# A two-layer graph network: both layers in one program, without the barrier between them

**Trace summary.** The page is one execution under the profiler, slowest core; times in us unless marked ns, Lnnn a source line. Parts: engine busy times, 40 slices in busy tenths (PEclk is TensorE's granted clock), DMA queues, the critical chain, the costliest instruction groups (busy, mean ns, idle before and its releaser), DMA issues. The chain is left out here.

```text
span 2068.4 us, 27939 instructions
## 1 busy us (share of the span) xinstructions
PE 1997.2 (97%) x8926; PEld 1615.4 (78%) x8926; DVE 1249.7 (60%) x2575; ACT 923.9 (45%) x1555; POOL 366.3 (18%) x322
## 2 busy tenths in 40 slices
PE   5899999999999999999999999999999993999999
PEld 3588888888888888888888888888888882888887
DVE  8555555555555555555555555555555535899996
ACT  3443443443434434434434344344343433777773
POOL 5201011011011010110110101101101103555551
PEclk8899999999999999999999999999999996999999
DMA  5202102022022020120220210202202205355553
GB/s 204 75 8 67 47 26 66 15 54 67 6 68 67 6 68 24 49 63 7 67 68 7 67 46 27 67 15 54 68 8 67 67 1 135 109 180 170 150 178 104
DMA packets 45989, 136.70 MB, mean 66 GB/s; under 512 B 8142, under 2 KB 8158, under 8 KB 38091
## 3 DMA queue, kind: packets, MB, share of 16 engines
q1 hardware_dynamic: 36205, 114.82, 19.3%
q0 software_dynamic: 9600, 20.59, 3.8%
q10 hardware_dynamic: 42, 0.02, 0.0%
HBM read 103.98 MB, written 42.43 MB: 71 GB/s over the span
## 5 line engine op out<-in xcount | busy, mean ns | idle before, releaser
L823 DVE TENSOR_TENSOR hid_lo<-hid_bank,hid_hi 128x500 fp32r<-128x500 f32 x240 | 162.9, 679 | 398.5 <-ACT hid_hi L737 256.2
L225 PE MATMUL out_bank<-w_hi,hid_lo 128*125 128x512 f32 x960 | 379.5, 395 | 0.0
L224 PE MATMUL out_bank<-w_lo,hid_hi 128*125 128x512 f32 x960 | 378.5, 394 | 0.0
L223 PE MATMUL hid_bank<-g_hi,w_hi 128*128 128x500 f32 x960 | 378.3, 394 | 0.0
L223 PE MATMUL out_bank<-w_hi,hid_hi 128*125 128x512 f32 x960 | 377.8, 394 | 0.0
L224 PE MATMUL hid_bank<-g_lo,w_hi 128*128 128x500 f32 x960 | 374.0, 390 | 0.0
L225 PE MATMUL hid_bank<-g_hi,w_lo 128*128 128x500 f32 x960 | 372.7, 388 | 0.0
L728 ACT ACTIVATE g_hi<-sum_bank 128x500 fp32r<-128x500 f32 x240 | 140.7, 588 | 327.3 <-DVE sum_bank L814 327.3
L734 ACT ACTIVATE hid_bank<-hid_bank,b_col 128x500 f32<-128x500 f32 x240 | 155.6, 648 | 239.0 <-PE hid_bank L225 238.8
L684 POOL COPY index<-slots_sb 128x1 int32 (+1 forms) x60 | 12.6, 210 | 1282.4 <-DVE rows_xr L143 1282.1
L814 DVE TENSOR_TENSOR sum_bank<-sum_bank,ht 128x500 f32<-128x500 f32 x240 | 152.5, 681 | 115.0 <-PE sum_bank L923 115.0
(11 more groups left out here) (172 smaller groups left out, 2848.3 us busy)
## 6 DMA issues: line engine op xcount, KB each, us to landing
mid<-res SPq DMA_DIRECT2D x20, 903.0 KB
res<-mid SPq DMA_DIRECT2D x20, 903.0 KB
h<-in_x SPq DMA_DIRECT2D x20, 896.0 KB
res<-in_x SPq DMA_DIRECT2D x20, 896.0 KB
out<-res SPq DMA_DIRECT2D x19, 896.0 KB
w_whole<-in_L_gnn_W SPq DMA_DIRECT2D x6, 1024.0 KB, 16.0
mid<-res SPq DMA_DIRECT2D x20, 104.8 KB
res<-mid SPq DMA_DIRECT2D x20, 104.8 KB
```

The costliest lines, as they stand in the source:

```text
L223: pe.matmul(bank, s_hi, m_hi, start=start, stop=False)
L224: pe.matmul(bank, s_hi, m_lo, start=False, stop=False)
L225: return pe.matmul(bank, s_lo, m_hi, start=False, stop=stop)
L823: dve.tensor_tensor(hid_lo[s % 2][:, :], hid_bank[s % 2][:, 0:BN], hid_hi[s % 2][:, :].bitcast(F32), ALU.subtract).then_inc(hid_ready, 1)
```

**Old kernel.**

- median of 3 runs: 2072.14 us (2067.15 to 2072.8)
- span of the profiled execution: 2068.4 us
- PE busy, whole span: 1997.2 us (97%)
- PE / DVE / ACT / POOL busy, 1775 to 2015 us: 240.00 / 231.14 / 173.19 / 127.09 us of 240
- ACT copy u_hi<-u_bank, mean: 587 ns
- DVE u_lo<-u_bank,u_hi, mean: 667 ns
- granted TensorE clock, 1700 to 1710, 1720 to 1740, 1900 to 2040 us: 1.00, 0.50, 1.00

**Computes.**

```python
# x: 10000 x 512 float32; 2500 edges src -> dst, sorted by dst, of 3 types
h = relu(layernorm(x))
out = h @ W_self + b_self                                  # layer 0
for r in range(3):
    agg = segment_sum(h[src] * (edge_type == r), dst)
    out = out + relu((h + agg) @ W1[r] + b1[r]) @ W2[r] + b2[r]
x = x + out

h = relu(layernorm(x))                                     # layer 1
# loops are added to the edges; dinv = rsqrt(degree)
g = segment_sum((h @ W_gcn)[src] * dinv[src] * dinv[dst], dst) + b_gcn
x = x + g @ W_dense + b_dense
```

**Change tried.** The second layer moves into the first layer's program block; the barrier is gone. Its row blocks (`res1`), gathered rows (`tiles1`) and indices lie over the first layer's weights, its split sums over `g_hi` and `g_lo`, and its sums in the first layer's PSUM banks. The transposes of a block start the PSUM accumulation to which the gathered rows are added, so the copy to `ht` and its addition are gone. In the last block of the first layer, the last four hidden steps are kept, and the second product over them is done by node group, so that each quarter is evicted and its statistics taken as it is done; the rows are stored by quarters, and scale and shift afterwards in a small store. GpSimd adds the bias in four instructions instead of one. The core of the diff:

```diff
+        layer1 = ExitStack()
+        with layer1:
+            res1 = [sb(f"res1_{i}", [P, J, XW], F32, layer1) for i in range(RES)]
+            tiles1 = [[sb(f"rows1_{i}_{n}", [128, k], dt, layer1) ...
         layer0 = ExitStack()
...
+            late_hi, late_lo = ([g[0][:, c, :] for c in range(KC)] for g in (g_hi, g_lo))
+            u_hi, u_lo = g_hi[1:], g_lo[1:]
+            u_bank = [*sum_bank, *hid_bank]
...
                 # SyncE
-                    sp.wait_ge(t_done, 2 * NB)
-                    sp.dma_start(h_wide[:, :, :].rearrange("p k n -> p (k n)"), fused_dram).then_inc(fused_in, 16)
-                    store(NB - 1)
+                    sp.wait_ge(self_done, NB)
+                    sp.dma_start(ws_whole[:, :, :].rearrange("p k n -> p (k n)"), fused_dram).then_inc(fused_in, 16)
...
+                    sp.wait_ge(z_done, STEPS * NB - KC)
+                    load1(0, 0)
+                    for j in range(J):
+                        sp.wait_ge(evacuated, J * NB + j + 1)
+                        for p0, p1 in PARTS:
+                            sp.dma_start(mid_blocks[NB - 1, p0:p1, j, 0:D], res[p0:p1, j, 0:D]).then_inc(stored_rows, 16)
+                    sp.wait_ge(outs.norm_ready, NB)
+                    sp.wait_ge(stored_rows, 32 * J)
...
+                            sp.dma_start(mid_blocks[NB - 1, p0:p1, :, D:XW], res[p0:p1, :, D:XW]).then_inc(stored, 16)
+                    sp.wait_ge(rows1[R - 1].gathered, 16)
+                    for i in range(1, RES):
+                        load1(i, i)
...
                 # GpSimd
+                    pool.wait_ge(c_done, J * (STEPS * NB + 2))
+                    for tile in (*rows1, more1.rows):
+                        pool.memset(tile.x[:, :], 0.0).then_inc(cleared1, 1)
+                    for w in range(TILES):
+                        pool.tensor_copy(index1[w][:, :], slot_src[:, w:w + 1]).then_inc(indexed1, 1)
+                    pool.wait_ge(cleared1, TILES + 1)
+                    pool.wait_ge(stored, 32 * NB)
+                    gather1(0, 0)
+                    gather1(1, 1)
+                    pool.wait_ge(bias_in, 16)
+                    add_bias(0, 0)
...
                 # ScalarE
+                    def summed1(b, place):
+                        for c in range(KC):
+                            if c < KC - 1:
+                                act.wait_ge(sum_done, (KC - 1) * b + c + 1)
+                            else:
+                                act.wait_ge(rows_used, R * (b + 1) + TILES)
+                            act.activation(u_hi[place % 2][:, c, :], u_bank[c][:, 0:BN], ACT.Copy).then_inc(u_high, 1)
...
+                    split1(0, 0)
+                    act.wait_ge(t_done1, KC)
+                    own1(1, 0, 1)
+                    summed1(0, 0)
+                    split1(0, 1)
+                    turns(act, body1)
...
                 # VectorE
+                    def evacuate_late(b):
+                        dve.wait_ge(biased, b + 1)
+                        for j in range(J):
+                            dve.wait_ge(c_done, J * (STEPS * b + STEPS - 2) + KC * (j + 1))
+                            dve.tensor_tensor(res[:, j, 0:D], res[:, j, 0:D], out_bank[j][0:P, :], ALU.add)\
+                                .then_inc(evacuated, 1)
+                            dve.wait_ge(evacuated, J * (b + 1) + j + 1)
+                            taken = outs.stats_on_vector(dve, j, res)
+                        return taken
...
+                    def body1(b, turn, i, left):
+                        evacuate1(b, i, (0,))
+                        if left > 1:
+                            summed1(b + 1, i + 1)
+                        if left > 2:
+                            split1(b + 2, turn, i + 2)
+                        evacuate1(b, i, range(1, J))
...
                 # TensorE
+                    def last(b):
+                        early(b)
+                        for s in range(STEPS - KC, STEPS):
+                            first(b, s)
+                        second(b, STEPS - KC - 1)
+                        pe.wait_ge(hid_ready, STEPS * (b + 1) + 2)
+                        for j in range(J):
+                            for s in range(STEPS - KC, STEPS):
+                                hi, lo = late_hi[s % KC], late_lo[s % KC]
+                                mm = split_product(pe, out_bank[j][0:P, :], (hi[:, j * P:(j + 1) * P], lo[:, j * P:(j + 1) * P]),
+                                                   (w2_hi[:, s, :], w2_lo[:, s, :]), False, s == STEPS - 1)
+                            mm.then_inc(c_done, KC)
+
+                    def aggregate1(b, turn, place):
+                        pe.wait_ge(h_ready1, J * (b + 1))
+                        for c in range(KC):
+                            if place:
+                                pe.wait_ge(u_ready, KC * (b - 1) + c + 1)
+                            for j in range(J):
+                                mm = pe.matmul(u_bank[c][:, j * P:(j + 1) * P], h[:, j, c * 128:(c + 1) * 128],
+                                               ident[0:P, 0:P], start=(j == 0), stop=False, is_transpose=True)
+                            mm.then_inc(t_done1, 1)
+                        for r in range(R):
+                            tile, n = tile_of(r, turn, place)
+                            pe.wait_ge(tile.ready, n + 1)
+                            for c in range(KC):
+                                mm = pe.matmul(u_bank[c][:, 0:BN], tile.xr[:, c * 128:(c + 1) * 128],
+                                               tile.select[:, :], start=False, stop=(r == R - 1))
...
+                    def body1(b, turn, i, left):
+                        pe.wait_ge(u_ready, KC * (b + 1))
+                        multiply(b, i, 0)
+                        if left > 1:
+                            aggregate1(b + 1, turn, i + 1)
+                        for j in range(1, J):
+                            multiply(b, i, j)
...
-                    transpose(0, True)
-                    aggregate(0, 0, 0)
-                    transpose(1)
-                    turns(pe, body)
+                    pe.wait_ge(fused_ready, 1)
+                    pe.wait_ge(evacuated, J * (NB + 1))
+                    aggregate1(0, 0, 0)
+                    turns(pe, body1)
```

More of the change, by code:

```diff
@@ L87, in build_program @@
         rounds_sb = sb("rounds_sb", [128, 1], I32)
+        RES, TURN, TILES = 4, 4, 2 * R
+        layer1 = ExitStack()
+        with layer1:
+            res1 = [sb(f"res1_{i}", [P, J, XW], F32, layer1) for i in range(RES)]
+            index1 = [sb(f"index1_{i}", [128, 1], I32, layer1) for i in range(TILES)]
+            tiles1 = [[sb(f"rows1_{i}_{n}", [128, k], dt, layer1)
+                       for n, k, dt in (("x", XW, F32), ("y", D, F32), ("xr", D, F32R), ("select", BN, F32R))]
+                      for i in range(TILES + 1)]
+            entry1 = sb("more1_entry", [128, 2], I32, layer1)
         layer0 = ExitStack()
@@ L102, in build_program, with __init__ @@
             LINKS = 6
-            def __init__(self, name, into, norm, share=None):
+            def __init__(self, name, into, norm, share=None, tiles=None):
                 self.norm = norm
@@ L107, in __init__ @@
                     self.x, self.y, self.xr, self.select, self.small = share.x, share.y, share.xr, share.select, share.small
+                elif tiles:
+                    self.x, self.y, self.xr, self.select = tiles
+                    self.small = None
                 else:
@@ L634, in build_program, with tile_of, turns @@
             sum_bank = [layer0.enter_context(nc.psum_tensor(f"sum_bank{i}", [128, 512], F32)) for i in range(2)]
-            fused_in, fused_high = sem("fused_in"), sem("fused_high")
+            late_hi, late_lo = ([g[0][:, c, :] for c in range(KC)] for g in (g_hi, g_lo))
+            u_hi, u_lo = g_hi[1:], g_lo[1:]
+            u_bank = [*sum_bank, *hid_bank]
+            rows1 = [Rows(f"rows1_{i}", layer0, False, tiles=tiles1[i]) for i in range(TILES)]
+            more1 = Rounds("more1", layer0, mid, Rows("more_rows1", layer0, False, tiles=tiles1[TILES]), entry1)
+            bias_in, cleared1 = sem("bias_in1"), sem("cleared1")
+            res_in1 = [sem(f"mid_in{i}") for i in range(RES)]
+            stored1 = [sem(f"out_stored{i}") for i in range(RES)]
+            indexed1, gathers1 = sem("indexed1"), sem("gathers1")
+            rows_used, sum_done = sem("rows_used1"), sem("sum_done1")
+            h_ready1, t_done1 = sem("h_ready1"), sem("t_done1")
+            u_high, u_ready = sem("u_high1"), sem("u_ready1")
+            out_done, evacuated1, biased1 = sem("out_done1"), sem("evacuated1"), sem("biased1")
+            def tile_of(r, turn, place):
+                return rows1[R * (place % 2) + r], TURN // 2 * turn + place // 2
+            def turns(engine, body):
+                with engine.Fori(0, NB // TURN - 1) as t:
+                    for i in range(TURN):
```

(143 more changed lines are left out.)

317 lines of the change are left out of this document (63 added, 254 removed).

**Effect.** Change in run time: -0.77%.

The changed kernel takes 2055.16 us (median of 4 runs, 2053.62 to 2056.36) against 2071.99 us before: ratio 0.9923, 95% interval 0.9909 to 0.9937, that is 13 to 19 us faster. The forecast was 2054 us, between 2046 and 2062.

The account below looks back on a forecast made before the run. TensorE was taken to bound both layers, its work unchanged. The passage gains 52.2 - 27.0 - 4.5 = 20.7 us, less about 2.5 us of low clock and 0.5 us of stall: 2054 us, between 2046 and 2062.

Parts of the forecast that it names:

- A block stays at 15.6 us: Second layer, steady stretch: TensorE's products, sums and transposes per block unchanged at 15.6 us; dropped additions and copies end no wait.
- The passage before is 52.2 us: Between the layers, kernel before: TensorE's last first-layer product ends at 1711.2 us, first second-layer product starts at 1763.4 us.
- Scale and shift ready 4 us after the last product: End of first layer: a quarter of evictions and statistics left, so scale and shift ready at about T+4, 5.5 us before.
- the third gather landed at 13.8 us: Between the layers: small store of 4 us, three gathers started 1.02 us apart, the third landing 3.4 us after its start.
- The load of block 1 takes 7.1 us: Second layer's start: after the third gather lands, ScalarE waits 7.1 us for block 1, then takes 2.93 us for its Relu.
- the 27 us forecast: Passage after the change: first second-layer product at T+27, counted from the end T of TensorE's last first-layer product.
- The load of block 1 is the last wait ahead of the first product: Second layer's start: ScalarE waits for block 1 and does its Relu ahead of block 0's copies, reaching T+23.9.
- Two and a half us go back to the low clock: Second layer's first products run at the low clock after the idle time, giving back about 2.5 us of the gain.
- half a us to a stall in the last block: First layer's last block: first products no longer alternate with the second ones, a stall costing 0.5 us.
- The strongest way to slower: Second layer: TensorE waits 1.5 us per block for transposes and sums; 19 blocks cost 28 us, 2083 us; slower 0.04.
- a forecast of 17.7 us: Net gain around the passage: 20.7 us, less about 2.5 us for the low clock and 0.5 us for a stall.

**Why the prediction was right, and where a step of it missed.**

The forecast was 2054 us, and 2055.16 us were measured. The gain lies where it was sought, in the passage from the start of the last first-layer product to the start of the first second-layer product, and not in the blocks. That the number came within 1.2 us is in part luck, as the sum at the end of this section shows.

**The main cause** is the single PSUM sum of the second layer, at the place where the pipeline starts. It takes the detour through ht (the copy of the transposes out of PSUM and its addition to the sums) off the way to the first second-layer product, and, with the order that goes with it, block 1's transposes and sums. With the one sum and its order put alone into the kernel before, barrier and all, the kernel took 2062.53 us, 9.0 us less (ratio 0.9957, interval 0.9941 to 0.9974), of the 16.8 us of the whole change. There the first product starts 3.2 us after ScalarE's Relu of block 1 ends; in the kernel before it was 19.1 us.

**What the rest is.** With the last block finished as before, the changed kernel took 2061.37 us, and its passage was 3.3 us longer (32.8 us for 29.5). With the second layer's start held until the first is stored, it took 2058.79 us, with a passage 2.8 us longer. Behind the first product 0.3 and 1.3 us of this came back, so the traces put 3.0 us on the finish and 1.5 us on the early start, for 9.1 us on the one sum and its order. The missing barrier and the early preparation are thus the smaller part, although they name the change.

Point by point:

- *A block stays at 15.6 us, and the four additions and copies less buy nothing in the steady stretch.* Right: TensorE is busy for 120.00 of 120 us from 1780 to 1900, and the 313.7 us behind the first product are the 306.5 us of before with 4.45 us of deferred work, 2.5 us of a low clock in the first group of products and 0.27 us in the transposes behind it.
- *The passage before is 52.2 us, from the last product's end.* Wrong by 1.5 us: it was 50.6 us (51.0 from start to start). The row taken for the first product, at 1763.4 us, came from a list of the longest pieces; the first product started at 1761.86 us.
- *Scale and shift ready 4 us after the last product, the third gather landed at 13.8 us.* Both times came out: the store of scale and shift is issued 4.2 us after that product's end (1709.28), and the loads that wait for the third gather are issued 13.8 us after it. The second is a hit by luck, as the terms given for it (4 us, a store of 4 us, two steps of 1.02 us and 3.4 us to land) add up to 13.4 us. The store took 3.6 us to the first gather, and the gathers started 1.3 us apart, as 1.02 us is what one takes and not the distance between two.
- *The load of block 1 takes 7.1 us, as before.* Mis-sized: 9.35 us, from 1723.07 to 1732.42. With this the passage is 29.1 us from the last product's end, for the 27 us forecast. In the three traced kernels whose gathers start 2 us apart around this load it took 7.1 to 7.3 us, in the four where they start 1.3 us apart and the wait can be read 8.4 to 9.6 us; whether that is the reason wasn't tried.
- *The load of block 1 is the last wait ahead of the first product.* Right, and tried: with the copies of block 0 ahead of that wait the passage was 25.6 us and the kernel took 2050.82 us.
- *Two and a half us go back to the low clock, half a us to a stall in the last block.* The first is right (2.5 us, and 0.27 us in the transposes behind). The second did not come: from the first product of the first layer's last block to the start of its last one it is 78.84 us after and 78.90 us before.
- *The strongest way to slower, that the transposes and sums in one piece make TensorE wait in each block.* Did not come: no wait of TensorE is left behind the first product. With TensorE's new order alone in the kernel before it did, for another reason: VectorE evicted too late, and the kernel took 2153.03 us.

The sum that results in the traces: 51.0 - 29.5 = 21.5 us shorter passage, less 7.2 us given back behind it, is 14.3 us, against a forecast of 17.7 us. The two missed sizes, 1.5 us too much in the passage before and 2.2 us too little in the load, both made the forecast too fast, and the stall that did not come took 0.5 us of this back. The medians say 16.8 us, with an interval of 13 to 19 us. The two traces differ by 16.3 us in all; the 2.0 us beyond the 14.3 stand ahead of the last block, in the setup (2.9 us shorter) and the first 19 blocks (1.0 us longer), code that the change leaves alone and that varies by as much between traces of the changed kernel and its variants. So the forecast came nearer to the medians than its own sum earns, and whether the change makes the setup a little shorter stays open.

A step that the prediction did not take at all is to ask which part of the change shortens the passage. It named the second layer's additions and copies only as idle in the steady stretch; in the passage they and what stood behind them were the main part.

What stays open: the one sum with the old order and the barrier was not tried, nor the bias in four instructions by itself. In the changed kernel, with block 1's sums ahead of the first products, the time was 2055.99 us, so the order in itself brought nothing there.

**What to carry to other kernels.**

Instructions that end no wait in the steady stretch can still be the chain that fills a pipeline at its start: count them there, block by block, up to the first product. Work that is moved behind the first product comes back at its full price and some clock, so subtract it (here 4.45 us of work and 2.8 us of clock), and look at what is left. An order of one engine that frees its neighbour's buffers later must be changed on both engines: here, changed on TensorE alone, it cost 82 us. And read the first event of a stretch from the timeline, not from a list that leaves out short pieces.

**What was not expected of the hardware.**

In the changed kernel VectorE's subtraction of 64 x 512 took 0.69 us alone and 5.71 us when it met GpSimd's four bias additions, 1724.65 to 1730.36 us against 1724.88 to 1729.80. It got in at none of the three seams between the four additions. With the bias as one addition of 4.54 us, in the kernel before with the one sum put into it, the same subtraction took 5.36 us, so the split into four gave VectorE nothing. The Trainium skill, page "SBUF — State Buffer", section "Who interferes with whom", says that a VectorE instruction with two SBUF inputs contends with a GpSimd instruction that reads SBUF, and that the one issued first keeps the ports for its whole length while the other is held. The trace agrees that VectorE is held, but not on the order: VectorE's start is on record 0.23 us ahead of GpSimd's, and in four other traces here 0.04 to 0.25 us ahead, and it was the one held each time. Here this cost nothing as long as ScalarE was waiting for the load of block 1. With the copies of block 0 moved ahead of that wait, TensorE's 4.1 us of waiting for the held subtraction stood on the way to the first product.
